# The odd heads' turned tiles leave PSUM through VectorE

## The chip, the cores and the metric

The kernel runs on one core of a Trainium2 chip. The core has a matrix engine (TensorE, PE in the profile), a vector engine (VectorE, DVE), an activation engine (ScalarE, ACT), a general engine (GpSimd, POOL) and an engine that only issues transfers here (SyncE, SP). The metric is the device time of one execution in microseconds (us); the median of some runs is compared.

## What is computed

For x of shape 16 x 512 x 128 the reference computes a modulated block:

```
mod = silu(c) @ wmod  ->  sa, ca, ga, sb, cb, gb  per batch row
h = layernorm(x) * (1 + ca) + sa
x = x + ga * gather_conv(h)          # 8 heads of 16 channels
h = layernorm(x) * (1 + cb) + sb
x = x + gb * experts(h)              # 8 experts, the best 2 for each token
```

and in gather_conv, per token and head:

```
freq, phase from h;  pos = clip(l + phase + freq * taps, 0, 511)   # 32 taps
gathered = h at floor(pos), and interpolated to the next token
w = kernel value of the tap's bin (64 bins from h)
y = sum over taps of w * gathered;  result y @ out_w.T
```

## The kernel before

The gather is done without a gather. For each token and head the kernel computes, for all 512 source positions, how much weight falls on each, turns that 128 x 512 tile around in the matrix engine, and multiplies it with steps of h. There are 8 pairs of batch rows; a pair has 8 rounds (r = 0 to 7, each one eighth of the tokens of both rows), and a round has 8 heads (h = 0 to 7). One head of one round is a tile, T = 64 i + 8 r + h, 512 in all. In what follows "round 4" means r = 4 of a pair, and "head 3" means h = 3 of a round.

A tile passes through these steps, each with a semaphore to the next:

- TensorE, `gap_on` (L985): a product of the tile's 32 parameters with constants, into one of four PSUM banks `ps_s`. "Gap matmul" below.
- ScalarE, `gap` (L775): Relu of the bank in place.
- TensorE, `tile_on` (L990) and `undone_on` (L994): two more products added to the bank.
- VectorE, `weighted` (L1303): maximum and multiplication with the kernel weights, into `aw` in SBUF; one or two instructions. "Weighting" below.
- TensorE, `turn_tile` (L1000): four transposes of 128 columns into one of two PSUM banks `ps_t`.
- ScalarE, `tile_evicted` (L783): a copy of the 512 columns out of `ps_t` to `att` in SBUF.
- TensorE, `weigh` (L1020): for four heads at a time, the sum over positions.

Every engine's order is written out by hand. TensorE's loop over T issues L994 for tile T+1, L990 for T+2 and L985 for T+3, and then the transposes of T; the three use different quarters of the array and usually start together. ScalarE's loop has the Relu of T+3 first and then the eviction of T. VectorE's has the weighting of T and then what else is due.

The two banks of `ps_t` serve all transposed things in a fixed order, `unit_order`: each tile, and between them the counts of the next round (after head 0), the edges (after heads 2 and 4), and in rounds 2 to 6, after heads 6 and 7, four-block units for the next pair or the last one. A unit may be written when the one two places before it is evicted. This wait is in `unit`, and before the change it counts one semaphore, `s_ev`, since ScalarE evicts every unit, in order.

Other work is hung into the loops at certain (r, h). ScalarE: `counted` (L767) after head 0, `edge_evicted` (L790) after heads 2 and 4, `copied` (L798) after head 3, and `centred` (L735), four activations that normalize half a pair, after heads 1 and 3 of round 1 (the next pair) and of round 2 (the last pair's second norm). VectorE: `edge_terms` (L1313) after head 2, `binned` (L1287, a bias added to 512 columns of PSUM) after head 5, statistics and means (L1198, L1205), `new_x` (L1320) after head 0 of round 1 and head 2 of round 6, and in round 4 the choice of experts for the last pair: `scores` (L1326, L1329) after head 2, `choices` (L1336, L1340) after head 4, `masks` (L1344 to L1348) after `binned` of head 5.

Behind the loop the last pair's rows are scattered, and then the experts run over 135 tiles of tokens (L1138 to L1159 on TensorE, with L1444 and L1450 on VectorE and L853 to L866 on ScalarE), and the sums are stored. The change does not touch that stage.

Of the kernel before, what the change touches and what calls it, by code (L numbers as in the profile page):

```python
# [5 lines left out]
HEADS, D, TAPS, BINS = 8, 16, 32, 64  # L6
P = 128
RES = 8
# [70 lines left out]
UNIT = {tag: n for n, tag in enumerate(ORDER)}  # L79
SIDES = side_order()  # L80
SIDE = {tag: n for n, tag in enumerate(SIDES)}
SLOTS = HEADS + 2
HALF = HEADS // QUAD

# [6 lines left out]
def build(nc, x, wave_wT, wave_b, kern_wT, kern_b, out_wT, w12T, w3T, gateT, cT, wmod,  # L91
# [23 lines left out]
    with ctx:  # L115
# [6 lines left out]
        def sem(name):  # L122
            return ctx.enter_context(nc.semaphore(name))
# [139 lines left out]
        s_kf = sem("end_terms_set")  # L263
        s_n, s_p, s_e = sem("count_added"), sem("gap_product"), sem("gap_ready")
        s_aw, s_at, s_ev, s_y, s_yy = sem("weighted"), sem("turned"), sem("evicted"), sem("y_product"), sem("y_copied")
        s_ga, s_ow, s_xo, s_gc, s_sc = sem("gains_loaded"), sem("out_weights_scaled"), sem("x_new"), sem("h2_ready"), sem("scores_read")
        s_oh, s_gd, s_tg, s_gate = (sem("choice_masks"), sem("score_gap"), sem("gap_tanh"),
                                           sem("gates_in_rows"))
# [224 lines left out]
        def _(pool):  # L493
# [95 lines left out]

            def h_steps(i):  # L590

                pool.wait_ge(s_ev, UNIT["ht", i, 1] + 1)
                if i:
                    pool.wait_ge(s_at, UNIT["dl", i - 1, 1] + 1)
                q = i % 2
                pool.tensor_tensor(dt[:, :, 0:RES - 1, :].rearrange("p b r t -> p r b t"), ht[:, q, 0:RES - 1, :].rearrange("p r (b t) -> p r b t", b=2),
                                   ht[:, q, 1:RES, :].rearrange("p r (b t) -> p r b t", b=2), ALU.subtract)
                pool.tensor_tensor(dt[:, :, RES - 1, 0:HP - 1], rows(ht[:, q, RES - 1, 0:1], [[HP, 2], [1, HP - 1]]),
                                   rows(ht[:, q, 0, 1:2], [[HP, 2], [1, HP - 1]]), ALU.subtract).then_inc(s_dt, 1)
# [109 lines left out]
        def _(act):  # L709
# [100 lines left out]
            for T in range(NT):  # L810
                i, R, r, h = T // TILES, T // HEADS, T // HEADS % RES, T % HEADS
                last, more = i - 1, i + 1 < PAIRS
                if T + BANKS - 1 < NT:
                    gap(T + BANKS - 1)
                tile_evicted(T)
                if h == 0 and R + 1 < NR:
                    counted(R + 1)
                if h == 2:
                    edge_evicted(R, 0)
                if h == 3 and R:  # L820
                    copied(R - 1)
                if h == 4:
                    edge_evicted(R, 1)
                if i:
                    if (r, h) in ((2, 1), (2, 3)):
                        centred(1, last, h // 2)
                    if r == 3 and h >= 6:
                        h2_turned(last, h - 6)
                    if (r, h) == (4, 5):
                        gap_tanh(last)  # L830
                if more:
                    if (r, h) in ((1, 1), (1, 3)):
                        centred(0, i + 1, h // 2)
                    if r == 2 and h >= 6:
                        h_turned(i + 1, h - 6)
                    if (r, h) == (3, 3):
                        waves(i + 1)
                    if r == 4 and h >= 6:
                        params_turned(i + 1, h - 6)
                    if r == 5 and h >= 6:  # L840
                        params_turned(i + 1, h - 4)
                    if r == 6 and h >= 6:
                        steps_turned(i + 1, h - 6)
# [34 lines left out]
        def _(pe):  # L878
# [12 lines left out]
            def unit(*tag):  # L891

                u = UNIT[tag]
                assert u == issued[0], (tag, ORDER[issued[0]])
                issued[0] += 1
                if u >= 2:
                    pe.wait_ge(s_ev, u - 1)
                return ps_t[u % 2]

            def aside(*tag):  # L900
# [32 lines left out]
                last.then_inc(s_at, 1)  # L933

            def waves(i):
                pe.wait_ge(s_ev, UNIT["ht", i, 1] + 1)
                bank = aside("wave", i)
                for r in range(RES):
                    last = nc.tensor.matmul(bank[:, r * 16:r * 16 + 16], ht[:, i % 2, r, :], ww[:, :], start=True, stop=True)
                last.then_inc(s_sd, 1)  # L940
# [26 lines left out]
            def counts(R):  # L967
                i, r = R // RES, R % RES
                if r == 0:
                    pe.wait_ge(s_ev, UNIT["ptt", i, 3] + 1)  # L970
                bank = unit("count", R)
                for g in range(2):
                    last = nc.tensor.matmul(bank[:, g * QUAD * EDGES:(g + 1) * QUAD * EDGES], ptt[:, i % 2, 2 * r + g, :], ce[:, :], start=True, stop=True)
                last.then_inc(s_at, 1)
# [33 lines left out]
                last.then_inc(s_at, 1)  # L1008

            def weigh(R, g):  # L1010
                pe.wait_ge(s_ev, UNIT["tile", HEADS * R + QUAD * g + QUAD - 1] + 1)
                if g == 0:
                    if R % RES == 0:
                        pe.wait_ge(s_ev, UNIT["dl", R // RES, 1] + 1)
                    if R:
                        pe.wait_ge(s_yy, R)
                for j in range(NJ):
                    for k in range(QUAD):
                        h = QUAD * g + k
                        last = nc.tensor.matmul(ps_y[ROWS * k:ROWS * k + ROWS, g * P:g * P + P], dl[:, R // RES % 2, j, h, :],  # L1020
                                                att[:, h, j * P:j * P + P], start=(g == 0 and j == 0), stop=(g == HALF - 1 and j == NJ - 1))
                last.then_inc(s_y, 1)

            def weigh_edges(R, g):
                pe.wait_ge(s_ev, UNIT["edge", R, g] + 1)
                if R % RES == 0 and g == 0:
                    pe.wait_ge(s_hld, 16 * 3 * (R // RES + 1))
                for k in range(QUAD):
# [15 lines left out]
                last.then_inc(s_sd, 1)  # L1044

            def scores(i):
                pe.wait_ge(s_ev, UNIT["h2", i, 1] + 1)
                if i == 0:
                    pe.wait_ge(s_late, NLATE)
                bank = aside("gate", i)  # L1050
                for r in range(RES):
                    last = nc.tensor.matmul(bank[:, r * 8:r * 8 + 8], h2t[:, r, :], gw[:, :], start=True, stop=True)  # L1052
                last.then_inc(s_sd, 1)
# [128 lines left out]
        def _(dve):  # L1182
# [107 lines left out]
            def weighted(T):  # L1290
# [13 lines left out]
                                                             rows(ks[:, R % 2, h, o:o + 1], [[0, b - a], [1, HP]]), ALU.max, ALU.mult)  # L1304
                ins.then_inc(s_aw, 1)

            def edge_terms(R):

                dve.wait_ge(s_ev, UNIT["count", R] + 1)
                dve.wait_ge(s_kd, R + 1)  # L1310
                if R >= 2:
                    dve.wait_ge(s_est[R % 2], 32 * (R // 2))
# [42 lines left out]
            for T in range(NT):  # L1355
                i, R, r, h = T // TILES, T // HEADS, T // HEADS % RES, T % HEADS
                last, more = i - 1, i + 1 < PAIRS
                weighted(T)
                if h == 2 and R + 1 < NR:
                    edge_terms(R + 1)  # L1360
                if h == 5 and R + 2 < NR:
# [32 lines left out]
                    new_x(i, 0)  # L1394
                if (r, h) == (7, 5):
                    second_spread(i, 0)
            i = PAIRS - 1
            new_x(i, 1)
            second_spread(i, 1)
# [158 lines left out]
```

## Time and profile before

| | us |
|---|---|
| median of 3 runs (1331.52 to 1336.67) | 1334.32 |
| the profiled execution | 1336.08 |
| its span, first to last instruction | 1334.0 |
| TensorE busy, of the span | 1141.6 (86%) |
| ScalarE busy | 916.3 (69%) |
| VectorE busy | 702.3 (53%) |
| GpSimd busy | 588.1 (44%) |
| mean granted clock of TensorE, of full speed | 0.956 |

The loop over the tiles takes the first 965 us or so, the experts the rest. Times in the rows are in us from the start of the span, durations in us unless marked ns; a line of the timeline gives start, duration, engine and line, operation, what it writes and reads, and, in brackets, how long its engine was idle before it and who ended that. Ends of matmuls are modelled, so for TensorE the starts are to be read. An instruction of ScalarE or VectorE can start before the end of the one before it: what it takes of its engine's queue is the time from its start to the next one's.

### The profile page before, as it was taken

To read this page: it belongs to the slowest core of one execution; us is meant where nothing else is said; L and a number is where in the kernel's file an instruction comes from. 1 tells how busy PE (TensorE), PEld (TensorE's weight loads), DVE (VectorE), ACT (ScalarE), POOL (GpSimd) and SP (SyncE) were. 2 spreads that over 40 slices of the span, in tenths; PEclk is the share of its full clock that TensorE was granted. 3 is DMA by queue.
4 is the path that set the end of the run, shared out by engine and by line. 5 is a ranking of instruction groups with operands and counts; after the bars stand their busy time and mean duration, and the time that the engine had idled before them with its cause. 6 is when DMAs were issued, how large, how long until landed. Compare 5 with 4: busy or idle time off the path is not lost. (4 is left out here: it accounts for less than half of the span.)

```text
span 1334.0 us, 34820 instructions
## 1 busy us (share of the span) xinstructions
PE 1141.6 (86%) x11855; PEld 741.1 (56%) x11855; DVE 702.3 (53%) x2252; ACT 916.3 (69%) x1906; POOL 588.1 (44%) x838
## 2 busy tenths in 40 slices
PE   5699999999999999999999999999922989999840
PEld 2366656656665665666566566656621656556520
DVE  4345655564665656566565656556551333333336
ACT  2488887888888788878878888887700555555520
POOL 4133155346436435633643563442436554545520
PEclk9899999999999999999999999999955999999975
DMA  5546446445645544554554455444412442222237
GB/s 181 156 123 175 112 144 162 136 134 165 156 124 167 163 125 140 168 144 121 168 162 127 143 151 138 143 140 116 150 64 68 138 133 72 71 71 71 68 138 262
DMA packets 213178, 179.81 MB, mean 135 GB/s; under 512 B 147600, under 2 KB 183184, under 8 KB 212368
## 3 DMA queue, kind: packets, MB, share of 16 engines
q1 hardware_dynamic: 204336, 159.68, 42.5%
q0 software_dynamic: 8672, 17.92, 4.1%
q8 instruction: 100, 1.64, 0.5%
q14 instruction: 70, 0.57, 0.2%
HBM read 95.42 MB, written 82.12 MB: 133 GB/s over the span
## 5 line engine op out<-in xcount | busy, mean ns | idle before, releaser
L1303 DVE SCALAR_TENSOR_TENSOR aw<-ps,ks 128x64 f32<-128x64 f32 (+7 forms) x960 | 382.0, 437 | 387.4 <-PE ps L994 342.8
L775 ACT ACTIVATE ps<-ps,f 128x512 f32<-128x512 f32 x512 | 343.4, 671 | 131.2 <-PE ps L985 131.2
L1000 PE MATMUL ps<-ident,aw 128*128 128x128 f32 x2048 | 332.9, 285 | 31.6 <-ACT att L783 15.9
L783 ACT ACTIVATE att<-ps 128x512 f32<-128x512 f32 x512 | 310.2, 606 | 11.5 <-PE ps L1000 11.2
L1000 PEld LDWEIGHTS ps<-ident,aw 128*128 128x128 f32 x2048 | 216.3, 141 | 157.9 <-issue 134.4
L604 POOL COPY kn<-kn 128x256 f32<-128x256 f32 x64 | 25.4, 397 | 436.8 <-DVE kn L1287 436.8
L990 PE MATMUL ps<-cn,ptt 32*128 32x512 bf16 x512 | 198.8, 388 | 13.9 <-ACT ps L775 13.9
L994 PE MATMUL ps<-cn,ptt 32*128 32x512 bf16 x512 | 198.7, 388 | 0.0
L985 PE MATMUL ps<-cp,ptt 32*128 32x512 bf16 x512 | 197.9, 389 | 0.0
L705 POOL DMA_INDIRECT y_scratch<-aw,idu x135 | 129.3, 958 | 129.4 <-ACT aw L866 128.1
L853 ACT ACTIVATE ee<-ps 128x256 f32<-128x256 f32 x135 | 51.9, 385 | 152.8 <-PE ps L1144 152.8
L573 POOL DMA_INDIRECT slot_scratch<-hrow,spotu x128 | 127.3, 995 | 48.2 <-issue 33.4
L1144 PE MATMUL ps<-kn,ee 128*128 x270 | 143.0, 612 | 0.0
L1020 PE MATMUL ps<-att,dl 128*32 128x128 f32 x4096 | 140.0, 278 | 0.1
L1450 DVE TENSOR_TENSOR aw<-ee,ps 128x256 f32<-128x256 f32 x135 | 56.9, 421 | 136.4 <-ACT ee L853 135.5
L1020 PEld LDWEIGHTS ps<-att,dl 128*32 128x32 f32 x4096 | 105.1, 110 | 22.2 <-ACT att L790 10.6
L994 PEld LDWEIGHTS ps<-cn,ptt 32*128 32x128 bf16 x512 | 46.4, 91 | 124.6 <-issue 121.2
L1138 PE MATMUL ps<-ident,dl 128*128 128x128 f32 x135 | 38.3, 283 | 55.0 <-DMA dl<-slot_scratch 32.7
L1007 PE MATMUL ps<-ident,ka 128*128 128x128 f32 x512 | 77.3, 274 | 7.8 <-POOL ka L617 7.8
L790 ACT ACTIVATE att<-ps 128x512 f32<-128x512 f32 x128 | 77.9, 608 | 8.3 <-PE ps L1007 8.3
L1159 PE MATMUL ps<-hgr,aw 128*128 x540 | 82.5, 275 | 0.1
L1151 PEld LDWEIGHTS ps<-ident,aw 128*128 128x128 f32 x270 | 38.0, 141 | 71.6 <-issue 46.4
(176 smaller groups left out, 1652.1 us busy)
## 6 DMA issues: line engine op xcount, KB each, us to landing
k_scratch<-kn SPq DMA_DIRECT2D x64, 512.0 KB, 3.5
ka<-e_scratch SPq DMA_DIRECT2D x64, 512.0 KB, 3.2
ks<-k_scratch SPq DMA_DIRECT2D x128, 130.0 KB, 3.3
e_scratch<-kr SPq DMA_DIRECT2D x128, 126.0 KB, 3.4
dl<-slot_scratch SPq DMA_DIRECT2D x135, 65.0 KB, 1.8
att<-y_scratch SPq DMA_DIRECT2D x16, 512.0 KB, 5.2
xc<-in_x SPq DMA_DIRECT2D x8, 512.0 KB, 5.9
h_scratch<-hx SPq DMA_DIRECT2D x16, 256.0 KB, 4.2
```

The source lines that it names most:

```text
L573: pool.indirect_dma_start(out=slots[:, :], out_offset=bass.IndirectOffsetOnAxis(ap=spotu[:, k * RES + r:k * RES + r + 1], axis=0), in_=hro ...
L705: pool.indirect_dma_start(out=yscr[:, :], out_offset=bass.IndirectOffsetOnAxis(ap=idu[:, s:s + 1], axis=0), in_=yrow[:, y, :], in_offset=N ...
L775: act.activation(ps_s[T % BANKS][:, :], ps_s[T % BANKS][:, :], ACT.Relu, scale=f27[:, i % 2, r, h:h + 1]).then_inc(s_e, 1)
L783: act.activation(att[:, h, :], ps_t[UNIT["tile", T] % 2][:, :], ACT.Copy).then_inc(s_ev, 1)
L985: nc.tensor.matmul(ps_s[T % BANKS][:, :], params, cp[at, :], start=True, stop=True).then_inc(s_p, 1)
L990: nc.tensor.matmul(ps_s[T % BANKS][:, :], params, cn[at, 0, :], start=False, stop=False, skip_group_check=True)
L994: nc.tensor.matmul(ps_s[T % BANKS][:, :], params, cn[at, 1, :], start=False, stop=True, skip_group_check=True).then_inc(s_n, 1)
L1000: last = nc.tensor.transpose(bank[:, j * P:j * P + P], aw[:, T % RING, j * P:j * P + P], ident[:, :])
L1020: last = nc.tensor.matmul(ps_y[ROWS * k:ROWS * k + ROWS, g * P:g * P + P], dl[:, R // RES % 2, j, h, :], att[:, h, j * P:j * P + P], start ...
L1144: nc.tensor.matmul(ps_h[j % 2][:, :], xT[:, j % 2, :], w12[:, bass.ds(experts[j % 8] * (2 * FF), 2 * FF)], start=True, stop=True).then_inc ...
L1159: last = nc.tensor.matmul(ps_z[j % 2][:, 0:C], hidT[:, j % 2, k * P:k * P + P], w3[:, bass.ds(experts[j % 8] * (HALVES * C) + k * C, C)], ...
L1303: ins = nc.vector.scalar_tensor_tensor(dst[:, a:b, :], src[:, a:b, :], -TAPS * SCALE, rows(ks[:, R % 2, h, o:o + 1], [[0, b - a], [1, HP]] ...
```

## The change

The tiles of odd heads are evicted by VectorE, with `tensor_copy` instead of ScalarE's activation. In VectorE's loop the copy of an odd head's tile comes right behind the weighting of the following, even head, ahead of the other work of that head; the last one comes behind the loop. ScalarE keeps the even heads and all other units. A second semaphore, `s_dv`, counts VectorE's evictions, and `EVICTION` gives for each unit its number among its own engine's, so that every wait that counted `s_ev` by the unit's place now counts the right one of the two (in `h_steps`, shown, and in the same way in `waves`, `counts`, `weigh_edges`, `scores` and `edge_terms`). The wait in `weigh`, which stood for all four heads of a half round, becomes two.

```diff
+def by_vector(tag):
+
+    return tag[0] == "tile" and tag[1] % 2 == 1
+
+
+def evictions():
+
+    done, counts = [0, 0], {}
+    for tag in ORDER:
+        k = by_vector(tag)
+        done[k] += 1
+        counts[tag] = done[k]
+    return counts
...
 def h_steps(i):
 
-                pool.wait_ge(s_ev, UNIT["ht", i, 1] + 1)
+                pool.wait_ge(s_ev, EVICTION["ht", i, 1])
...
-                tile_evicted(T)
+                if h % 2 == 0:
+                    tile_evicted(T)
...
                 if u >= 2:
-                    pe.wait_ge(s_ev, u - 1)
+                    old = ORDER[u - 2]
+                    pe.wait_ge(s_dv if by_vector(old) else s_ev, EVICTION[old])
...
             def weigh(R, g):
-                pe.wait_ge(s_ev, UNIT["tile", HEADS * R + QUAD * g + QUAD - 1] + 1)
+                pe.wait_ge(s_ev, EVICTION["tile", HEADS * R + QUAD * g + QUAD - 2])
+                pe.wait_ge(s_dv, EVICTION["tile", HEADS * R + QUAD * g + QUAD - 1])
...
+            def tile_evicted(T):
+
+                R, h = T // HEADS, T % HEADS
+                dve.wait_ge(s_at, UNIT["tile", T] + 1)
+                if R:
+                    dve.wait_ge(s_y, weighed(R - 1, "tile", h // QUAD))
+                nc.vector.tensor_copy(att[:, h, :], ps_t[UNIT["tile", T] % 2][:, :]).then_inc(s_dv, 1)
...
                 weighted(T)
+                if T and h % 2 == 0:
+                    tile_evicted(T - 1)
...
+            tile_evicted(NT - 1)
```

## Rows read from the trace of the kernel before

**Rows 1.** Busy time by stage, pair 2: window, length, engines, granted clock, DMA share, GB/s.

```profile
276.00:392.00 116.00, 110.36 (x1336) 72.12 (x1332) 68.95 (x218) 97.29 (x190) 57.16 (x86) 1.00 0.54 148
```

**Rows 2.** Groups by line and shape: count, busy us, mean ns of one, idle before.

```profile
L783 ACT ACTIVATE att<-ps 128x512 f32<-128x512 f32 x512 | 310.2, 606 | 11.5 <-PE ps L1000 11.2
...
L1444 DVE COPY ee<-ps 128x128 f32<-128x128 f32 x135 | 38.4, 284 | 44.9 <-PE ps L1138 44.8
```

**Rows 3.** The list of waits: who waited for whom, us in total, times, longest.

```profile
DVE aw L1303 <- PE ps L994: 342.8, 329, 2.5
...
ACT ps L775 <- PE ps L985: 131.2, 210, 1.8
```

**Rows 4.** Timeline of an ordinary round, ScalarE and TensorE.

```profile
502.01 0.66 ACT L775 ACTIVATE ps<-ps,f 128x512 f32<-128x512 f32 x1 [0.20 <-PE ps L985]
...
502.89 0.39 PE L990 MATMUL ps<-cn,ptt 32*128 32x512 bf16 x1
```

**Rows 5.** Timeline of ScalarE, round 1 of pair 4.

```profile
524.46 0.62 ACT L783 ACTIVATE att<-ps 128x512 f32<-128x512 f32 x1
524.94 1.78 ACT L735 ACTIVATE hx<-xc,shift,rstd 128x128 f32<-128x128 f32 x4
526.50 0.71 ACT L775 ACTIVATE ps<-ps,f 128x512 f32<-128x512 f32 x1
...
528.64 0.64 ACT L783 ACTIVATE att<-ps 128x512 f32<-128x512 f32 x1
...
530.93 0.74 ACT L775 ACTIVATE ps<-ps,f 128x512 f32<-128x512 f32 x1
```

**Rows 6.** Timeline of TensorE, the same round, heads 3 and 5.

```profile
526.60 0.38 PE L994 MATMUL ps<-cn,ptt 32*128 32x512 bf16 x1
527.26 0.38 PE L990 MATMUL ps<-cn,ptt 32*128 32x512 bf16 x1 [0.28 <-ACT ps L775]
...
530.63 0.39 PE L994 MATMUL ps<-cn,ptt 32*128 32x512 bf16 x1
531.73 0.39 PE L990 MATMUL ps<-cn,ptt 32*128 32x512 bf16 x1 [0.71 <-ACT ps L775]
```

**Rows 7.** Timeline of TensorE, round 2 of pair 4, heads 3 and 5.

```profile
541.91 0.38 PE L990 MATMUL ps<-cn,ptt 32*128 32x512 bf16 x1 [0.23 <-ACT ps L775]
...
546.33 0.39 PE L990 MATMUL ps<-cn,ptt 32*128 32x512 bf16 x1 [0.66 <-ACT ps L775]
```

**Rows 8.** Timeline of VectorE, round 4 of pair 2, heads 2 to 6.

```profile
339.19 0.82 DVE L1313 SCALAR_TENSOR_TENSOR kr<-en,kd 128x504 f32<-128x504 int32 x1
...
340.87 0.76 DVE L1303 SCALAR_TENSOR_TENSOR aw<-ps,ks 128x256 f32<-128x256 f32 x2
...
342.47 0.09 DVE L1336 MATCH_VALUE_LOAD topi<-top,sc 128x8 f32 x1
...
343.78 0.75 DVE L1303 SCALAR_TENSOR_TENSOR aw<-ps,ks 128x256 f32<-128x256 f32 x2
344.44 0.68 DVE L1287 TENSOR_TENSOR kn<-ps,kbias 128x512 f32<-128x512 f32 x1
345.04 0.19 DVE L1344 CAST topf<-topi 128x64 f32<-128x64 uint32 x1
...
346.91 1.41 DVE L1303 SCALAR_TENSOR_TENSOR aw<-ps,ks 128x256 f32<-128x256 f32 x4
```

**Rows 9.** Timeline of TensorE, the same round, transposes of heads 3 and 6.

```profile
341.80 0.63 PE L1000 MATMUL ps<-ident,aw 128*128 128x128 f32 x4
...
347.71 0.66 PE L1000 MATMUL ps<-ident,aw 128*128 128x128 f32 x4 [0.74 <-DVE aw L1303]
```

**Rows 10.** Timeline of VectorE and TensorE, round 6 of pair 4, head 3.

```profile
602.50 0.76 DVE L1303 SCALAR_TENSOR_TENSOR aw<-ps,ks 128x384 f32<-128x384 f32 x2
...
603.87 0.63 PE L1000 MATMUL ps<-ident,aw 128*128 128x128 f32 x4
```

**Rows 11.** Timeline of VectorE, round 4 of pair 4, weighting of head 3.

```profile
573.51 0.76 DVE L1303 SCALAR_TENSOR_TENSOR aw<-ps,ks 128x256 f32<-128x256 f32 x2 [1.08 <-issue]
```

More of the change, by code:

```diff
@@ L81 @@
 SIDE = {tag: n for n, tag in enumerate(SIDES)}
+def by_vector(tag):
[7 more added lines that the diff above has]
+    return counts
+EVICTION = evictions()
 SLOTS = HEADS + 2
@@ L265, in build @@
         s_aw, s_at, s_ev, s_y, s_yy = sem("weighted"), sem("turned"), sem("evicted"), sem("y_product"), sem("y_copied")
+        s_dv = sem("tile_evicted_by_vector")
         s_ga, s_ow, s_xo, s_gc, s_sc = sem("gains_loaded"), sem("out_weights_scaled"), sem("x_new"), sem("h2_ready"), sem("scores_read")
@@ L935, in waves @@
             def waves(i):
-                pe.wait_ge(s_ev, UNIT["ht", i, 1] + 1)
+                pe.wait_ge(s_ev, EVICTION["ht", i, 1])
                 bank = aside("wave", i)
@@ L969, in counts @@
                 if r == 0:
-                    pe.wait_ge(s_ev, UNIT["ptt", i, 3] + 1)
+                    pe.wait_ge(s_ev, EVICTION["ptt", i, 3])
                 bank = unit("count", R)
@@ L1010, in weigh @@
             def weigh(R, g):
-                pe.wait_ge(s_ev, UNIT["tile", HEADS * R + QUAD * g + QUAD - 1] + 1)
+                pe.wait_ge(s_ev, EVICTION["tile", HEADS * R + QUAD * g + QUAD - 2])
+                pe.wait_ge(s_dv, EVICTION["tile", HEADS * R + QUAD * g + QUAD - 1])
                 if g == 0:
                     if R % RES == 0:
-                        pe.wait_ge(s_ev, UNIT["dl", R // RES, 1] + 1)
+                        pe.wait_ge(s_ev, EVICTION["dl", R // RES, 1])
                     if R:
@@ L1024, in weigh_edges @@
             def weigh_edges(R, g):
-                pe.wait_ge(s_ev, UNIT["edge", R, g] + 1)
+                pe.wait_ge(s_ev, EVICTION["edge", R, g])
                 if R % RES == 0 and g == 0:
@@ L1046, in scores @@
             def scores(i):
-                pe.wait_ge(s_ev, UNIT["h2", i, 1] + 1)
+                pe.wait_ge(s_ev, EVICTION["h2", i, 1])
                 if i == 0:
@@ L1305, in weighted @@
                 ins.then_inc(s_aw, 1)
+            def tile_evicted(T):
[4 more added lines that the diff above has]
+                nc.vector.tensor_copy(att[:, h, :], ps_t[UNIT["tile", T] % 2][:, :]).then_inc(s_dv, 1)
             def edge_terms(R):
-                dve.wait_ge(s_ev, UNIT["count", R] + 1)
+                dve.wait_ge(s_ev, EVICTION["count", R])
                 dve.wait_ge(s_kd, R + 1)
```

## The prediction

> **What bounds the kernel now.** I read three views in this order: busy time by stage, the list of waits, and the timeline of a few rounds. In the stage of pair 2, TensorE is busy 110.36 of 116.00 us, ScalarE 97.29 and VectorE 68.95, and the granted clock is 1.00, the 2.4 GHz level [rows 1]. TensorE is the engine to follow, so taking work off ScalarE pays only where TensorE waits for ScalarE. The list of waits says how rare that is: ScalarE itself waited for the gap matmul (L985) ahead of 210 of its 512 Relu operations, and VectorE waited for the undo matmul (L994) 329 times, 342.8 us in all [rows 3]. Both have spare time, on average.
>
> In an ordinary round the odd evictions are off the path. ScalarE's Relu at 502.01 had waited 0.20 us for the gap matmul, so an earlier ScalarE would not start it earlier, and TensorE's next group (L990, 502.89) follows that Relu's end at once [rows 4]. The evictions that TensorE does wait for there (the transposes of heads 1, 3 and 5 need the bank of heads 0, 2 and 4) are those of even heads, and these stay on ScalarE.
>
> It is otherwise where ScalarE also normalizes (L735, four activations behind the evictions of heads 1 and 3). In round 1 of pair 4, L994 of head 3 starts at 526.60, but L990 only at 527.26; at head 5 they start at 530.63 and 531.73 [rows 6]. Usually both start together, so TensorE loses 0.66 and 1.10 us, and both waits end with a Relu that had waited for nothing but its own queue [rows 5]. Round 2 shows the same, with remaining idle times of 0.23 and 0.66 us where round 1 has 0.28 and 0.71, so 0.05 less each: 0.61 and 1.05 [rows 7]. Seven pairs have the round 1 form (0 to 6) and seven the round 2 form (1 to 7), 14 rounds.
>
> **Part 1: 256 ScalarE evictions removed.** An eviction is 606 ns long [rows 2], but the next operation starts 0.48 us after it does (524.46 to 524.94) [rows 5], and that is what removing one gives back. Round 1, worked through: without the eviction of head 1 the normalization starts at 524.46, and the Relu of 526.50 at 526.02; L990 moves from 527.26 to 526.78, still 0.18 behind L994, so all 0.48 us come through. Without the eviction of head 3 (528.64) the Relu of 530.93 starts 0.96 earlier, at 529.97, and L990 moves from 531.73 to 530.77. L994 of head 5 would be ready at 530.15, so the wait is still there and nothing is cut off: 0.96 us for the round. Round 2's waits (0.61, 1.05) also hold two times 0.48. Gain: 14 x 0.96 = 13.4 us. Elsewhere I cost the removal at nothing: the next Relu waits for TensorE anyway [rows 4].
>
> **Part 2: 256 VectorE copies added.** The trace has no 512-column copy by VectorE. Its copy of 128 columns out of PSUM takes 284 ns [rows 2]; the bias addition of 512 columns out of PSUM (L1287) takes 0.68 us, and its successor starts 0.60 us after it (344.44 to 345.04) [rows 8]. The operation of the same width from the same memory is nearest, so I take 0.60 us per copy in a full queue. From below it is bounded by ScalarE's 0.48 [rows 5]; from above by the 0.82 of L1313, the longest 504-column operation in that stretch [rows 8].
>
> The Trainium skill (VectorE: DVE Perf Modes, the section on the TRN2 errata) gives VectorE 120 cycles plus one per column out of PSUM at 0.96 GHz, ScalarE 172 plus one at 1.2 GHz: 658 and 570 ns, an estimate from that page by which the job moves to the dearer engine. The rows show 606 ns for ScalarE and no such VectorE copy; with 0.66 in place of 0.60 the sum below would be about 1.3 us less of a gain.
>
> A copy of an odd head h is queued behind the weighting (L1303) of head h+1 and in front of all that follows on VectorE at that even head. It waits for that odd head's transposes, which TensorE issues before the undo matmul that the next weighting needs, so this wait holds nothing up that could run. In most rounds it falls into VectorE's idle time, 342.8 us in 329 waits or 1.04 us each [rows 3], and where it runs over, the transposes that need the next weighting come later still. Cover is gone in two places.
>
> Round 6, head 2: the weighting of head 3 starts at 602.50 straight from a full queue, and its transposes at 603.87, 1.37 us later [rows 10]. They could start 0.80 us after the weighting does (346.91 to 347.71) [rows 8, 9], so there are 0.57 us of cover for the 0.60 of the copy: about 0.04 us lost, 8 times: 0.3 us.
>
> Round 4 of pairs 1 to 7: here the choice of experts fills VectorE, and TensorE already waits for it: the transposes of head 6 at 347.71 stand idle 0.74 us for the weighting that began at 346.91 [rows 8, 9]. Three copies are queued into this. Copy of head 1 before the edge terms (339.19): the weighting of head 3 goes from 340.87 to 341.47, its transposes from 341.80 to 342.27 (+0.47). Copy of head 3: it starts when these end, 342.27 + 0.63 + 0.10 for the hand-over (my share of the 0.80 above) = 343.00, and frees the queue at 343.60; the choices take 1.31 (342.47 to 343.78), so the weighting of head 5 is at 344.91. Then 0.66 to the bias addition, 0.60 for it, 1.87 for the masks (345.04 to 346.91): the weighting of head 6 is at 348.04 instead of 346.91, and its transposes at 348.84, +1.13 us. The copy of head 5, behind it, holds the bank that the next unit wants by about 0.2 us more, of which ScalarE's eviction of head 6, on the path of head 7 anyway, hides all but 0.02. So 1.15 us per pair. Pairs 4 and 7 differ: VectorE is idle 1.08 us before the weighting of head 3 [rows 11], which hides the first copy and leaves 0.65. Loss: 5 x 1.15 + 2 x 0.65 = 7.05 us.
>
> **Part 3: the waits.** TensorE's wait before the weighted sums (L1020) becomes two. They fall on times when both evictions are long done, and I cost them at nothing; 0.05 us for each of 128 would be 6 us. The last tile's copy ends perhaps 0.1 us later than ScalarE's (0.68 against 0.60). SyncE and GpSimd instructions do not move.
>
> **The sum.** -13.4 + 7.05 + 0.3 + 0.1 = -6.0 us on the profiled execution, whose own time is 1336.08 us: 1330.1. That execution lies 1.76 us above the median of the runs, 1334.32, so I forecast 1328.3 for the median, 0.45% faster. What follows the loop is one chain and just moves earlier.
>
> **Rivals.**
> Copies free (faster): the copies of round 4 cost little, because VectorE's queue drains faster than I assume, and the whole 13.4 us stays: 1321 us. For: TensorE's waits in rounds 1 and 2 are sure, and VectorE is busy only 59% [rows 1]. Against: no idle time in round 4 between 342.47 and 346.91 [rows 8].
>
> Half the gain: in rounds 1 and 2 only the first 0.48 us comes through, as the second Relu then waits for something that the trace hides behind ScalarE's queue (a copy that holds a bank, a weighting that is late). 14 x 0.48 = 6.7 against 7.45: +0.7, 1335 us. For: once ScalarE is earlier, VectorE is next. Against: L990 would still wait 0.62 us for a Relu that starts straight from its queue [rows 5, 6].
>
> Copies dear (slower): a copy holds VectorE much longer than 0.60, because it is blocked while GpSimd works. In round 4 two copies count fully, 7 times, in round 6 one, 8 times: each 0.1 us more on a copy costs 1.4 + 0.8 = 2.2 us. Break-even is at 0.60 + 0.27 = 0.87 us; at 1.2 us the time is 6 x 2.2 = 13.2 us above the forecast, 1341.5, slower than before. Against: L1287 also reads PSUM and writes SBUF, and is through in 0.60 [rows 8]. The Trainium skill (SBUF, "Who interferes with whom") says that a VectorE copy in a two-port mode and a GpSimd instruction block each other whole; its page on VectorE allows that mode only from SBUF. Of the rows, 284 ns for 128 columns [rows 2] is not a doubled rate.
>
> That the change doesn't do what it says is unlikely: the tensor_copy of L1444 runs on VectorE [rows 2].
>
> **How the numbers follow.** Forecast 0.60, with its own range 1325.5 to 1333: the copy from 0.48 to 0.82 moves it by -2.6 to +4.8. Copies free 0.15. Half the gain 0.15. Copies dear 0.10. The range reaches to the first two, 1320.5 to 1337, and leaves out most of the last. A measurement of this kernel tells about 0.5% from no change, here 6.7 us: the forecast sits just inside. Faster: 0.24 of the 0.60, and 0.15 = 0.39. Same: 0.36, 0.15, and 0.02 of the last = 0.53. Slower: 0.08.
>
> **What would show it.** Right: in rounds 1 and 2, L990 waits near 0.18 and 0.62 us behind L994, each round 0.96 shorter; in round 4 the transposes of head 6 come 1.1 us later behind the weighting; the new copy's group near 680 ns; ordinary rounds unchanged to 0.05 us. Wrong: a copy group over 800 ns, weightings late in ordinary rounds, round 4 no longer than before, or 0.05 us more before every L1020.

## The result, and the profile after

| | before | after |
|---|---|---|
| median of the runs | 1335.27 us (11 runs, 1331.52 to 1337.25) | 1332.56 us (11 runs, 1328.29 to 1334.1) |
| ratio, with its 95% interval | | 0.9975 [0.9963, 0.9987] |
| profiled execution, its own time | 1336.08 us | 1334.1 us |
| its span | 1334.0 us | 1332.0 us |
| mean granted clock | 0.956 | 0.955 |

The kernel is 2.7 us faster by the medians and 3.3 us by the ratio (0.25% of 1335). The forecast was 6.0. The direction and the range (1320.5 to 1337) held, the size did not: the interval of the ratio leaves out 1, and it also leaves out the forecast's 0.9955.

The page of after: the busy time of each engine, and two groups by line (busy us, mean ns; idle before, released by).

```profile
PE 1143.9 (86%) x11855; PEld 743.6 (56%) x11855; DVE 859.9 (65%) x2508; ACT 788.1 (59%) x1650; POOL 588.7 (44%) x838
...
L1335 DVE COPY att<-ps 128x512 f32<-128x512 f32 x256 | 175.7, 686 | 20.1 <-PE ps L1021 13.8
...
L802 ACT ACTIVATE att<-ps 128x512 f32<-128x512 f32 x256 | 151.8, 593 | 14.3 <-PE ps L1021 14.2
```

The work went where it was sent: ScalarE loses 128 us of busy time, VectorE gains 158, and the span moves by 2.0. L1335 is the new copy and L802 the evictions left with ScalarE. The other lines of this kernel that answer to those of before: gap matmul L1006, L1011 and L1015 for L990 and L994, transposes L1021, Relu L794, normalizations L754, weighting L1325, edge terms L1343, bias addition L1309, `out_weights` on GpSimd L569.

The list of waits of after (who waited for whom: us in total, times, longest), against [rows 3]:

```profile
ACT ps L794 <- PE ps L1006: 233.4, 220, 2.6
...
DVE aw L1325 <- PE ps L1015: 170.6, 225, 2.3
...
PE ps L1021 <- DVE aw L1325: 15.4, 23, 2.4
```

The reader should see slack changing hands. ScalarE's waiting for TensorE rises from 131.2 to 233.4 us, VectorE's falls from 342.8 to 170.6. Neither is time of the kernel. The third line is: TensorE's waiting for a weighting, which is what round 4 is about. The list of before has for it:

```profile
PE ps L1000 <- DVE aw L1303: 10.2, 17, 3.1
```

**Rounds 1 and 2.** Round 1 of pair 4 in after, ScalarE and then TensorE (start, us, engine, line, what it does; in brackets the idle time before it):

```profile
524.11 1.78 ACT L754 ACTIVATE hx<-xc,shift,rstd 128x128 f32<-128x128 f32 x4
525.66 0.71 ACT L794 ACTIVATE ps<-ps,f 128x512 f32<-128x512 f32 x1
...
529.64 0.72 ACT L794 ACTIVATE ps<-ps,f 128x512 f32<-128x512 f32 x1
```

```profile
526.25 0.38 PE L1015 MATMUL ps<-cn,ptt 32*128 32x512 bf16 x1
526.43 0.39 PE L1011 MATMUL ps<-cn,ptt 32*128 32x512 bf16 x1
...
529.81 0.39 PE L1015 MATMUL ps<-cn,ptt 32*128 32x512 bf16 x1
530.41 0.38 PE L1011 MATMUL ps<-cn,ptt 32*128 32x512 bf16 x1 [0.22 <-ACT ps L794]
```

Where [rows 6] has 0.66 and 1.10 us between the two matmuls, there are now 0.18 and 0.60 (in round 2 of the same pair, 0.12 and 0.55). The Relu no longer starts behind an odd eviction. By the starts of TensorE's matmuls from one round to the next (medians of pairs 1 to 6), round 1 went from 14.71 to 13.74 us and round 2 from 15.44 to 14.47: 0.97 each.

**Round 4.** VectorE in round 4 of pair 5, with one operation of GpSimd ahead of it, against [rows 8], and TensorE's transposes of heads 3, 5 and 6, against [rows 9]:

```profile
683.25 1.28 POOL L569 TENSOR_TENSOR owg<-ow,gab 128x512 f32<-128x512 f32 x1
683.57 0.68 DVE L1335 COPY att<-ps 128x512 f32<-128x512 f32 x1
684.16 0.91 DVE L1343 SCALAR_TENSOR_TENSOR kr<-en,kd 128x504 f32<-128x504 int32 x1
...
687.43 0.69 DVE L1335 COPY att<-ps 128x512 f32<-128x512 f32 x1
688.04 0.09 DVE L1366 MATCH_VALUE_LOAD topi<-top,sc 128x8 f32 x1
...
690.01 0.68 DVE L1309 TENSOR_TENSOR kn<-ps,kbias 128x512 f32<-128x512 f32 x1
690.61 0.18 DVE L1374 CAST topf<-topi 128x64 f32<-128x64 uint32 x1
...
691.61 0.96 DVE L1378 TENSOR_TENSOR both<-oh 128x64 bf16<-128x64 f32 x1
692.49 0.74 DVE L1325 SCALAR_TENSOR_TENSOR aw<-ps,ks 128x256 f32<-128x256 f32 x2
```

```profile
686.73 0.66 PE L1021 MATMUL ps<-ident,aw 128*128 128x128 f32 x4 [0.59 <-DVE aw L1325]
...
690.15 0.66 PE L1021 MATMUL ps<-ident,aw 128*128 128x128 f32 x4 [0.23 <-DVE aw L1325]
...
693.29 0.66 PE L1021 MATMUL ps<-ident,aw 128*128 128x128 f32 x4 [1.15 <-DVE aw L1325]
```

Each copy holds the queue for 0.60 us (683.57 to 684.16). The first one lies wholly inside GpSimd's `out_weights` (683.25 to 684.53) and is no longer for it. VectorE has no gap from head 2 to head 6, and TensorE stands idle ahead of head 3 and, for 1.15 us where it was 0.74, ahead of head 6. Round 4 by windows (from one round's first matmul to the next's; length, busy time of each engine, granted clock, DMA share, GB/s), before in pairs 2 and 4, then after in pairs 3, 5 and 6:

```profile
335.28:350.64 15.36, 14.29 (x173) 9.87 (x172) 10.96 (x50) 11.96 (x23) 6.28 (x12) 1.00 0.78 166
566.88:583.76 16.88, 15.81 (x174) 10.73 (x174) 10.97 (x50) 12.12 (x23) 6.24 (x12) 0.90 0.55 153
```

```profile
448.62:466.09 17.47, 16.00 (x173) 10.69 (x173) 13.37 (x54) 10.05 (x19) 6.84 (x13) 0.90 0.61 168
679.66:696.22 16.56, 14.52 (x173) 9.84 (x173) 13.43 (x54) 9.97 (x19) 6.89 (x13) 1.00 0.67 174
794.73:811.91 17.18, 15.13 (x173) 10.13 (x173) 13.44 (x54) 9.97 (x19) 6.89 (x13) 0.96 0.69 158
```

At full clock round 4 goes from 15.36 to 16.56. But in one and the same execution the round is also 1.5 us longer in before (16.88) and 0.6 to 0.9 us longer in after, each time with a granted clock under 1.00. A stretch with a granted clock under 1.00 is called a clock fall below. These rows decided where the missing gain went.

### The profile page after: what moved, and what is told of

The parts are those of the page before. It is cut to its first block and busy times, and to the rows that moved or that the text cites. A ratio compares the mean times of both kernels' runs of the same rounds, so it can differ in the third digit from the quotient of the medians.

```text
span 1332.0 us, 34891 instructions
## 1 busy us (share of the span) xinstructions
PE 1143.9 (86%) x11855; PEld 743.6 (56%) x11855; DVE 859.9 (65%) x2508; ACT 788.1 (59%) x1650; POOL 588.7 (44%) x838
## 5 line engine op out<-in xcount | busy, mean ns | idle before, releaser
L1325 DVE SCALAR_TENSOR_TENSOR aw<-ps,ks 128x64 f32<-128x64 f32 (+7 forms) x960 | 379.9, 435 | 207.8 <-PE ps L1015 170.6
L794 ACT ACTIVATE ps<-ps,f 128x512 f32<-128x512 f32 x512 | 342.4, 669 | 233.5 <-PE ps L1006 233.4
L1021 PE MATMUL ps<-ident,aw 128*128 128x128 f32 x2048 | 335.0, 287 | 36.2 <-ACT att L802 15.5
L1021 PEld LDWEIGHTS ps<-ident,aw 128*128 128x128 f32 x2048 | 217.3, 142 | 163.3 <-issue 124.5
L1011 PE MATMUL ps<-cn,ptt 32*128 32x512 bf16 x512 | 199.3, 389 | 3.5 <-ACT ps L794 3.5
L1015 PE MATMUL ps<-cn,ptt 32*128 32x512 bf16 x512 | 199.2, 389 | 0.0
L1006 PE MATMUL ps<-cp,ptt 32*128 32x512 bf16 x512 | 198.4, 390 | 0.0
L1335 DVE COPY att<-ps 128x512 f32<-128x512 f32 x256 | 175.7, 686 | 20.1 <-PE ps L1021 13.8
L802 ACT ACTIVATE att<-ps 128x512 f32<-128x512 f32 x256 | 151.8, 593 | 14.3 <-PE ps L1021 14.2
L1015 PEld LDWEIGHTS ps<-cn,ptt 32*128 32x128 bf16 x512 | 46.5, 91 | 124.9 <-issue 121.6
L809 ACT ACTIVATE att<-ps 128x512 f32<-128x512 f32 x128 | 77.2, 603 | 8.8 <-PE ps L1028 8.8
```

The source lines that it names most:

```text
L794: act.activation(ps_s[T % BANKS][:, :], ps_s[T % BANKS][:, :], ACT.Relu, scale=f27[:, i % 2, r, h:h + 1]).then_inc(s_e, 1)
L802: act.activation(att[:, h, :], ps_t[UNIT["tile", T] % 2][:, :], ACT.Copy).then_inc(s_ev, 1)
L1006: nc.tensor.matmul(ps_s[T % BANKS][:, :], params, cp[at, :], start=True, stop=True).then_inc(s_p, 1)
L1011: nc.tensor.matmul(ps_s[T % BANKS][:, :], params, cn[at, 0, :], start=False, stop=False, skip_group_check=True)
L1015: nc.tensor.matmul(ps_s[T % BANKS][:, :], params, cn[at, 1, :], start=False, stop=True, skip_group_check=True).then_inc(s_n, 1)
L1021: last = nc.tensor.transpose(bank[:, j * P:j * P + P], aw[:, T % RING, j * P:j * P + P], ident[:, :])
```

## The experiments

The kernels that change which tiles VectorE copies do it in one function; the loops of both engines and the wait in `weigh` follow it.

### Rounds 1 and 2 alone, and everything but round 4

Three edits of `by_vector`, of which the third is in the next section, cut the change into the gain, the loss and the rest.

```diff
 def by_vector(tag):
-    return tag[0] == "tile" and tag[1] % 2 == 1
+    if tag[0] != "tile":
+        return False
+    r, h = tag[1] // HEADS % RES, tag[1] % HEADS
+    return r in (1, 2) and h in (1, 3)
```

> VectorE copies out only heads 1 and 3 of rounds 1 and 2; ScalarE evicts all other tiles. Theory A (the gain sits in the two rounds with ScalarE's normalizations and nowhere else): rounds 1 and 2 are 0.96 us shorter, as in the changed kernel, all other rounds as before, so 13.4 us less, about 1322 us, ratio 0.990. Theory B (the gain needs every odd tile off ScalarE, the changed kernel's 2.7 us is what relief brings): ratio 0.997 or above.

Measured: 1322.54 us (5 runs), ratio 0.9902 [0.9887, 0.9917]. Thirty-two copies of the 256 (28 of them ahead of one of the waits) bring 0.98%, 13.1 us: the whole of the term that the prediction put at 13.4.

```diff
-    return r in (1, 2) and h in (1, 3)
+    return r != 4 and h % 2 == 1
```

> The change without round 4: VectorE copies the odd heads of all rounds but 4. Theory A (copies in the other rounds are covered by VectorE's idle time, round 4 alone gives the gain back): the same time as with only heads 1 and 3 of rounds 1 and 2, ratio 0.990. Theory C (256 copies cost something everywhere, 0.04 us each as extra waits on TensorE): 8 to 10 us more than that kernel, ratio 0.997.

Measured: 1321.86 us (5 runs), ratio 0.9897 [0.9882, 0.9911], the same as the kernel above within the intervals. It has 192 more copies, and the doubled wait ahead of 112 of the 128 weighted sums; in the trace the rounds in which they are stay within 0.03 us in pairs 1 to 6 (round 3 of pair 0 is 0.04 longer, round 6 of pair 7 is 0.18 shorter). So the idea that the copies or the waits of the other rounds eat the gain falls. Only round 4, in which it has no copy, grew from 15.36 to 15.80 us in five pairs and to 15.58 in pair 1 (2.4 us in all, about what the intervals can hide). The rows of GpSimd and VectorE in pair 5 say why:

```profile
677.03 1.28 POOL L572 TENSOR_TENSOR owg<-ow,gab 128x512 f32<-128x512 f32 x1
677.38 1.48 DVE L1348 SCALAR_TENSOR_TENSOR kr<-en,kd 128x504 f32<-128x504 int32 x1
```

The edge terms, a VectorE operation of 0.67 us when alone, take 1.48 us beside GpSimd's scaling of the output weights. In before the two overlap only in part (0.82 in [rows 8]); here GpSimd's operation starts 3.56 us into the round where before has 2.91. Its chain of work waits for a VectorE operation at the end of round 3, which now stands behind the copy of head 5, and so it is pushed under the edge terms.

### Round 4 alone

```diff
-    return r in (1, 2) and h in (1, 3)
+    return r == 4 and h % 2 == 1
```

> The change in round 4 alone, heads 1, 3, 5 and 7. Theory A: round 4 of pairs 1 to 7 is 1.0 to 1.2 us longer and nothing is shorter, 7 to 8 us more, ratio 1.0055. Theory D (beside VectorE's lateness, the longer standstill of TensorE in round 4 makes its granted clock fall more often, 1 to 1.5 us each time): round 4 of more than two pairs shows a granted clock of 0.90, and the ratio is 1.007 to 1.009. If the copies were free in round 4: ratio 1.000.

Measured: 1342.26 us (6 runs), ratio 1.0053 [1.0038, 1.0068]: 7.1 us slower. Its trace has round 4 at 16.33 us in six pairs, 0.97 longer each, and no clock fall, so theory D's falls are not in this trace; pair 7 goes from 14.53 to 15.86. Gain alone and loss alone make -13.1 + 7.1 = -6.0 us, where the full change is at -3.3. That this is the forecast to the digit is chance: the forecast had 1.15 in five pairs and 0.65 in two, the trace has 0.97 in six and 1.33 in one. The intervals (2.0 us either way for each part, so 2.8 for their sum, and 1.6 for the full change) overlap, so the times alone prove no interaction. The traces do: round 4 is 16.33 here and 16.56 in after, the 0.2 us being the overlap with GpSimd that the copies of round 3 bring about.

### The changed kernel again, twice

The kernel is unchanged, so there is no diff.

> The changed kernel once more, for a second trace. Theory D1 (the falls of the clock in round 4 belong to the kernel): the same pairs, 2, 3, 6 and 7, show them. Theory D2 (they come and go from one execution to the next): other pairs or another number of them, 1 to 1.5 us each in the length of the round; rounds 1 and 2 and the undisturbed rounds 4 keep their lengths to 0.05 us in either case.

> The changed kernel a third time, for a third trace. If the copies' standstills of TensorE in round 4 make its clock fall more often, this shows two or more rounds with a granted clock below 1.00 again (four and two in the first two traces); if that number is chance, any number from none to four, and round 4 is 16.55 us wherever the clock is 1.00.

Measured: 1330.42 us (5 runs), ratio 0.9967 [0.995, 0.9983], and 1333.51 us in a single run. The lengths of round 4 in pairs 0 to 7, from the traces:

```
after         13.58 16.33 17.48 17.47 16.56 16.56 17.18 16.24
after again   13.53 16.91 16.54 16.54 16.55 16.54 16.55 17.00
after, third  13.57 16.33 16.56 17.47 17.47 17.47 16.53 16.71
```

Where the granted clock is 1.00, the value of pairs 2 to 6 repeats to 0.03 us (16.53 to 16.56). The long ones come and go among these pairs from one execution to the next, so they don't belong to a pair of the program. (Pair 7 has a fall in all three traces, once early and twice late.) They are of two kinds. The early kind begins 3.2 to 3.5 us into the round, 0.3 to 0.6 us behind the end of the router's matmuls (L1074). After, pair 3, in stretches of one microsecond (columns as above):

```profile
451.00:452.00 1.00, 1.00 (x10) 0.75 (x10) 0.14 (x1) 0.10 (x1) 0.86 (x2) 1.00 0.82 244
452.00:453.00 1.00, 1.00 (x14) 0.64 (x15) 0.94 (x3) 0.56 (x1) 0.99 (x2) 0.53 1.26 189
453.00:454.00 1.00, 1.00 (x25) 0.94 (x20) 1.00 (x3) 0.00 (x0) 0.49 (x1) 0.50 0.53 84
454.00:455.00 1.00, 1.00 (x16) 0.18 (x8) 0.80 (x11) 0.00 (x0) 0.00 (x0) 0.50 0.08 13
455.00:456.00 1.00, 1.00 (x10) 1.00 (x8) 0.75 (x2) 0.78 (x2) 0.00 (x0) 0.77 0.54 101
456.00:457.00 1.00, 0.98 (x10) 0.55 (x9) 0.36 (x2) 1.00 (x3) 0.00 (x0) 1.00 0.82 157
```

The late kind begins 14.7 to 15.7 us into the round, 1.3 to 2.1 us behind the end of the standstill ahead of head 6. After, pair 6:

```profile
807.00:808.00 1.00, 0.21 (x3) 0.00 (x0) 1.00 (x3) 0.66 (x1) 0.56 (x1) 1.00 0.78 307
808.00:809.00 1.00, 0.64 (x4) 0.42 (x4) 1.00 (x3) 0.00 (x0) 0.42 (x3) 1.00 1.01 317
809.00:810.00 1.00, 0.93 (x10) 0.58 (x10) 0.72 (x3) 0.95 (x2) 0.14 (x1) 1.00 0.95 318
810.00:811.00 1.00, 1.00 (x17) 0.81 (x18) 1.00 (x3) 0.69 (x2) 0.00 (x0) 0.73 0.23 74
811.00:812.00 1.00, 1.00 (x18) 0.43 (x7) 0.19 (x1) 0.00 (x0) 0.00 (x0) 0.50 0.03 12
812.00:813.00 1.00, 1.00 (x6) 0.56 (x7) 0.45 (x2) 0.98 (x2) 0.00 (x0) 0.50 0.55 100
```

Read the third column from the right, the granted clock: 1.00, then 0.50 (the 1.2 GHz level) and 1.00 again behind it. Read in steps of half a microsecond, all 16 early and 7 late falls of the 14 traces last the same 3.4 us. The late fall shown begins at about 810.5; in the three microseconds ahead of 810 TensorE was busy 0.21, 0.64 and 0.93. Ahead of the early one it shows as fully busy, with the router's many short matmuls.

### The kernel before again, twice

> The kernel before once more, for a second trace. If the falls of TensorE's granted clock in round 4 come and go from one execution to the next, the two 1.5 us longer rounds 4 are in other pairs than 4 and 7, or their number differs; if they belong to the kernel, they are in pairs 4 and 7 again.

> The kernel before, a third trace: its first has two rounds 4 below a clock of 1.00, its second none. If the changed kernel (four, two and four) has more of them by nature, this one has two or fewer; if their number is chance, it can be as high as four.

Measured, one run each: 1334.18 and 1334.54 us. The first has no clock fall: round 4 at 15.36 us in pairs 1 to 6 and 14.53 in pair 7. The second has one, in pair 3 (16.88). The trace on which the prediction rests had two, in pairs 4 and 7. Pair 4 in the first of the two, round 4 as a window, and the weighting of head 3:

```profile
566.21:581.57 15.36, 14.29 (x173) 9.87 (x172) 10.93 (x50) 11.95 (x23) 6.25 (x12) 1.00 0.65 165
```

```profile
571.76 0.76 DVE L1303 SCALAR_TENSOR_TENSOR aw<-ps,ks 128x256 f32<-128x256 f32 x2
```

At full clock this weighting starts straight from a full queue, as in pair 2. In the trace of the prediction the weighted sums ahead of it (L1020, 32 matmuls) took 1.94 us instead of 1.08. So the 1.08 us of VectorE idle in [rows 11] was the trace of a clock fall, TensorE being late, and no property of pair 4.

### Round 4 alone, again

The same kernel as in round 4 alone.

> The change in round 4 alone, a second trace. If the falls of the clock there are tied to the longer standstills of TensorE in round 4, at least two rounds 4 show a granted clock below 1.00; the first trace of this kernel shows none. If they are not tied to them but to the changed kernel's whole rhythm, or to chance: none or one, with round 4 at 16.33 us in pairs 1 to 6.

Measured: 1344.67 us in a single run, with three falls (pairs 1, 4 and 5) where the first trace had none. Pair 2 at full clock, then pair 4 with an early and pair 5 with a late fall:

```profile
337.09:353.42 16.33, 14.52 (x175) 9.85 (x175) 13.20 (x54) 9.97 (x19) 6.29 (x12) 1.00 0.64 152
570.62:588.10 17.48, 16.01 (x175) 10.68 (x175) 13.30 (x54) 9.99 (x19) 6.25 (x12) 0.90 0.56 150
688.54:705.76 17.22, 15.40 (x173) 10.24 (x173) 13.30 (x54) 9.97 (x19) 6.25 (x12) 0.94 0.62 159
```

So the falls don't need the copies of the other rounds, and one kernel has none of them in one execution and three in the next.

### The gains scaled one round later

If the overlap with GpSimd costs time in round 4, moving `out_weights` from round 4 to round 5 on GpSimd's side should give it back.

```diff
-                    if r == 4:
+                    if r == 5:
                         out_weights(i)
```

> The changed kernel with one GpSimd operation (out_weights, 1.27 us, two SBUF inputs) moved from round 4 to round 5. In round 4 of the changed kernel the edge terms on VectorE, which also read two SBUF inputs, last 0.89 to 1.71 us instead of 0.67 while that operation runs. Theory P (the two hold each other up, and a VectorE queue that the copies have filled passes it on to TensorE): the edge terms are back at 0.67 in every round 4, round 4 is 16.33 us instead of 16.55 and 13.20 instead of 13.55 in pair 0, 1.9 us less in all than the changed kernel. Rival (the edge terms are long for another reason, the order of work in round 4): they stay at 0.89, round 4 at 16.55.

Measured: 1332.8 us (12 runs), ratio 0.9974 [0.9962, 0.9986], no better than the change as it is. The mechanism is there: the edge terms are back at 0.67 us, round 4 is at 16.33 instead of 16.56, and that of pair 0 at 13.20 instead of 13.58.

```profile
683.88 0.67 DVE L1343 SCALAR_TENSOR_TENSOR kr<-en,kd 128x504 f32<-128x504 int32 x1
```

```profile
679.37:695.69 16.32, 14.52 (x173) 9.83 (x172) 13.20 (x54) 9.96 (x19) 6.87 (x13) 1.00 0.70 186
```

But that trace has five clock falls, and the length of its loop is 886.9 us, where the three traces of after have 884.6 to 886.8. A saving of 1.9 us was expected and not measured. In rounds with an early fall there is none: they last 17.47 us here as in after. With what the falls of each trace cost taken off, the loop is 880.8 us here and 882.2 to 882.3 in the three of after, 1.4 to 1.5 us less. Whether the twelve runs had more falls than after's, their times can't say.

### Four copies in rounds 1 and 2

After the change L1011 still waits 0.60 us at head 5, for a Relu behind normalizations. Could heads 2 and 4 go as well?

```diff
-    return r in (1, 2) and h in (1, 3)
+    return r in (1, 2) and h in (1, 2, 3, 4)
```

> VectorE copies heads 1, 2, 3 and 4 of rounds 1 and 2, ScalarE evicts all other tiles. With heads 1 and 3 alone L990 still waits 0.18 and 0.61 us for a Relu in these rounds. Theory A (ScalarE's queue is what those waits are made of): the second falls to about 0.2, 0.4 to 0.5 us less in each of 14 rounds, 6 to 7 us less than with heads 1 and 3, ratio 0.985. Rival (VectorE, with four copies in a round, becomes what ends them, as the transposes of heads 3 and 5 now wait for its copies of heads 2 and 4): no gain over heads 1 and 3, ratio 0.990.

Measured: 1319.65 us (5 runs), ratio 0.9882 [0.9867, 0.9897]. The interval overlaps that of heads 1 and 3 alone. By the trace, round 1 stays at 13.74 and round 2 goes from 14.47 to 14.37. Pairs 0 and 7 differ: round 1 of pair 7, where nothing is normalized, grows from 12.61 to 13.73, that of pair 0 shrinks from 13.74 to 13.09. Over all pairs the two rounds save 0.4 us, where 6 to 7 were expected. Round 1 of pair 4, VectorE and TensorE:

```profile
523.02 0.75 DVE L1330 SCALAR_TENSOR_TENSOR aw<-ps,ks 128x64 f32<-128x64 f32 x2
...
523.69 0.68 DVE L1340 COPY att<-ps 128x512 f32<-128x512 f32 x1
...
524.51 0.63 PE L1024 MATMUL ps<-ident,aw 128*128 128x128 f32 x4 [0.61 <-DVE att L1340]
```

L1014 (the L1011 of after) waits 0.42 us there instead of 0.60. But the transposes behind it now wait for a bank that VectorE empties, and VectorE does so only behind its weighting (523.02, then the copy at 523.69): they start 1.00 us after L1014 (523.51 to 524.51), where the kernel with heads 1 and 3 alone has 0.60. The wait has changed its engine: the rival "once ScalarE is earlier, VectorE is next" is right one step further on than where the prediction weighed it.

### The masks of the choices two heads later

The standstill at head 6 has VectorE's three mask operations in front of it (690.61 to 692.49 in the rows above). They are wanted only later. The changed kernel, with one edit:

```diff
-                    if (r, h) == (4, 5):
+                    if (r, h) == (4, 7):
                         masks(last)
```

> The changed kernel with VectorE's masks (1.87 us, at head 5 of round 4) moved behind the weighting of head 7. If VectorE's lateness in round 4 is what gives the gain back: TensorE's standstill of 1.2 us before the transposes of head 6 is gone, round 4 is about 15.5 us instead of 16.55 where the clock stays at its upper level, and up to 0.6 us of it returns in round 5, where the transposes of head 0 wait for the copy of head 7; 4 to 7 us less than the changed kernel, ratio 0.992 to 0.994. If TensorE's clock falls behind that standstill, the falls at the end of round 4 are gone too; those right behind the router's matmuls at its start can stay. If the time was lost elsewhere: ratio 0.997.

Measured: 1321.84 us (5 runs), ratio 0.9904 [0.989, 0.9918], better than expected.

```profile
672.00:687.36 15.36, 14.34 (x175) 9.93 (x175) 12.29 (x54) 9.86 (x19) 6.86 (x13) 1.00 0.68 162
```

Round 4 is at 15.36 us again with all its copies (the head 6 standstill is gone and pays for the one at head 3), and this trace has no clock fall of either kind.

### The two best parts together

Heads 1 to 4 in rounds 1 and 2, no copy elsewhere, and the masks at head 7:

```diff
-    return tag[0] == "tile" and tag[1] % 2 == 1
+    if tag[0] != "tile":
+        return False
+    r, h = tag[1] // HEADS % RES, tag[1] % HEADS
+    return r in (1, 2) and h in (1, 2, 3, 4)
...
-                    if (r, h) == (4, 5):
+                    if (r, h) == (4, 7):
                         masks(last)
```

> Heads 1 to 4 of rounds 1 and 2 copied by VectorE, and the masks moved behind the weighting of head 7. In the kernel before, TensorE already stood still 0.8 us before the transposes of head 6 in round 4 and 0.2 before those of head 7. If that standstill was VectorE's queue alone, round 4 falls from 15.36 to about 14.35 us, 7 us less than with the copies of heads 1 to 4 alone: about 1313 us, ratio 0.983.

Measured: 1314.05 us (5 runs), ratio 0.9847 [0.983, 0.9863], faster than either of the two kernels it is made of.

```profile
667.59:682.17 14.58, 14.28 (x175) 9.92 (x175) 9.82 (x50) 11.86 (x23) 6.27 (x12) 1.00 0.73 183
```

Round 4 is 14.58 us here (14.35 was expected), 0.78 below before's. So the standstill at head 6 had been in the kernel all along, and part of what the masks' move brings has nothing to do with the copies.

## Why the prediction was right or wrong

**Rounds 1 and 2: right.** The removed evictions bring 0.97 us a round where 0.96 was worked out, 13.5 us in 14 rounds, and the waits of round 1 are 0.18 and 0.60 where 0.18 and 0.62 stood. The kernel with these copies alone measures 13.1 us. "Half the gain" falls.

**The copy's price: right.** Duration 673 to 693 ns over all 256, median 691, and 0.60 us of queue, as was read off the bias addition [rows 8]. The Trainium skill (VectorE: DVE Perf Modes, the section on the TRN2 errata) gives the estimate of 658 ns that the prediction worked out from it; the copy's measured length is 5% above that, but what its queue pays is the 0.60 from start to start. "Copies dear" falls: no copy was held up by GpSimd, not even the six that lie wholly inside its `out_weights` (678 to 692 ns).

**Ordinary rounds, round 6 and the waits ahead of L1020: nothing, as costed or less.** The other rounds moved by 0.02 us at most in pairs 1 to 6. Round 6's 0.3 us in all is not to be seen either; in pair 7 that round is 0.19 us shorter.

**Round 4: the step that failed.** The sum put the loss there at 7.05 us; the traces have 8.6 at full clock and about 2.0 more from the clock, 10.6. The chain of waits, from the copy over a late weighting to late transposes, was right. Three steps of its price were not.

First, the clock was taken as given. The prediction read a granted clock of 1.00 in one pair and had no term for falls. This is the largest part, 2.0 us, worked out below.

Second, "pairs 4 and 7 differ". The idle time of [rows 11] was a clock fall of that one execution, so all pairs from 1 on pay. The cover itself was read rightly: in a round with an early fall in both kernels the copies cost 17.47 - 16.88 = 0.59 us, where 0.65 stood. It was given to the pairs, and it belongs to the execution.

Third, pair 0, whose round 4 was costed at nothing, pays 0.35, because GpSimd's `out_weights` now falls onto the edge terms. After, pair 0:

```profile
108.67 1.28 POOL L569 TENSOR_TENSOR owg<-ow,gab 128x512 f32<-128x512 f32 x1
...
108.78 1.71 DVE L1343 SCALAR_TENSOR_TENSOR kr<-en,kd 128x504 f32<-128x504 int32 x1
```

At full clock: 0.35 for pair 0, 0.97 for pair 1, 1.19 for each of pairs 2 to 6 (forecast 1.15) and 1.3 for pair 7 (as in round 4 alone, since pair 7 has a fall in every trace of after), together 8.6 where 7.05 stood. In a middle pair the transposes start later in the round by 0.55 us at head 3, 0.77 at head 5 and 1.20 at head 6; the forecast had 0.47 and 1.13 for heads 3 and 6.

That 1.15 comes so near to 1.19 is luck in part. The chain that it was worked out from is the one of round 4 alone, and that measures 0.97 (0.32 at head 3): the first copy moves the edge terms behind the end of GpSimd's operation, and they take 0.67 us instead of 0.82. In after the copies of the other rounds move GpSimd's operation later too, and the edge terms take 0.9. The prediction had neither.

It also said that the transposes of head 6 come 1.1 us later behind the weighting. That was worded wrongly: they come that much later in the round, while their own idle time grows by 0.41 (0.74 to 1.15), the rest having been lost at heads 3 and 5.

The Trainium skill (SBUF — State Buffer, "Who interferes with whom") states that VectorE and GpSimd share one pair of SBUF ports under an exclusive lock. The prediction weighed that for the copy, where it doesn't show. It shows on the edge terms, which read both operands from SBUF: 0.67 us alone, 1.48 and 1.71 beside GpSimd. In pair 0 of before the order is the other way round: the edge terms start first (108.07) and keep their 0.67 us, and GpSimd's operation, started at 108.13, takes 1.75 instead of 1.28. That the lock is the cause is the page's explanation; the runs show that moving GpSimd's operation away restores the 0.67.

**The clock: missing from the sum.** Counted over all traces:

```
kernel                    traces   early falls   late falls
before                    3        3             0
after                     3        6             4
round 4 alone             2        2             1
gains one round later     1        3             2
the other five            5        2             0
```

An early fall costs 1.5 us in before (16.88 against 15.36) and 0.9 in after (17.47 against 16.55), where TensorE would have waited at head 3 anyway. A late one costs 1.3: in pair 6 of after 0.62 in round 4 (17.18 against 16.56) and 0.66 in round 5 (13.99 against 13.33). After has 4 x 1.3 / 3 = 1.7 us of late and 6 x 0.92 / 3 = 1.8 us of early falls per execution, before 1.5 us of early ones: 2.0 us more.

**The sum as measured:** -13.5 + 8.6 + 2.0 = -2.9 us, between the 2.7 of the medians and the 3.3 of the ratio. The traces bear it out: from round 1 of pair 0 to the start of the last round before takes 890.4, 887.3 and 888.9 us, after 886.8, 884.6 and 886.4, 2.9 less in the mean. With the cost of the falls taken off it is 887.3 to 887.4 against 882.2 to 882.3: at full clock the change is worth about 5 us. (What lies outside, the first round and the time from the start of the last round on, varies by 1.8 and 2.4 us among the 14 traces whatever the kernel, so that the sum meets the medians to some tenths is partly luck.) Of the 3.1 us that the forecast had too much, about half is round 4's term and more than half the clock's, with 0.3 and 0.1 coming back from the two small terms that were nothing.

**What is shown and what is not.** That the late falls belong to the lengthened standstill at head 6 is shown by association, seven in the 42 rounds of the six traces that have it and none in the 56 of the eight that don't, and by the kernel that moves the masks: the standstill went, and with it round 4's loss. Why the early falls take some pairs and not others of the same program is open. The counts per kernel rest on one to three traces each, so the 2.0 us are an estimate from few; in particular, that after has twice the early falls of before is not established. (The traces with the long standstill have 11 early falls in 42 rounds, the others 5 in 56.)

## What to carry over

Moving an eviction to another engine pays only where a wait of TensorE ends with the giving engine's queue, here 14 of 64 rounds, and costs wherever the taking engine's queue ends one, here 7 and, by way of GpSimd, one more; 32 well-placed copies brought four times what all 256 did (13.1 against 3.3 us). An idle time that stands in one pair and not in its identical neighbours should be laid beside the granted clock of that stretch before it is counted as cover, and a second trace of the kernel before settles it. Ahead of adding work to a full queue, see what there could be moved out of it: the masks two heads later removed the change's loss and were worth more than the change.

## What of the hardware was not expected

TensorE's granted clock fell to 0.50 for 3.4 us in some of the identical rounds of an execution and not in others, in pairs that change from one execution to the next, for 0.9 to 1.5 us a fall. It did so 0.3 to 0.6 us behind a run of sixteen short matmuls with eight columns each (L1074, 1.85 us), while the engine shows as busy, in 16 of 98 such rounds; and 1.3 to 2.1 us behind a standstill of 1.15 us in 7 of 42. A standstill of 0.74 us at the same place had no fall behind it in the three traces of before.

A VectorE operation on two SBUF operands more than doubled (0.67 to 1.71 us) beside a GpSimd operation of 1.28 us, while 256 copies from PSUM stayed within 673 to 693 ns, six of them wholly beside that same operation. So a change of VectorE's timing in one round can cost time in the next by way of GpSimd, without either engine being near its limit.
